# Cross attention on eight cores: the first text's column sums move from TensorE to GpSimd, and VectorE's order around the score maxima is rewritten

## The chip, the cores and the metric

One Trainium2 chip, all 8 cores. Each core does two of the sixteen batches and runs the same program. The time is device microseconds of the slowest core; a verdict goes by the median of several executions. Engines in the profile: PE is TensorE, PEld its weight loads, ACT is ScalarE, DVE is VectorE, POOL is GpSimd, SP is the queue that issues most transfers.

## The reference, cut to what matters

```python
text_p  = H_l @ W_text  + b_text           # (16, 512, 512) @ (512, 512)
audio_p = H_a @ W_audio + b_audio          # (16, 512, 384) @ (384, 512)
Q = layer_norm(text_p,  g1, beta1)         # over the last axis
K = layer_norm(audio_p, g2, beta2)
alpha = softmax(Q @ K.T / sqrt(512))
H = (alpha @ audio_p) @ W_out + b_out
out = layer_norm(H + H_l, g_out, beta_out)
```

## The kernel before

A core holds two batches, called 0 and 1. Both projections are computed transposed: hidden columns on the 128 partitions in four chunks of 128, the 512 sequence rows along the free axis. So the sum over the hidden columns that a layer norm needs is a sum over chunks and then over partitions. The mean is already zero, because the weights and biases are centred beforehand; only the sum of squares is needed.

Each fp32 product is made of three matmuls on rounded halves: hi x hi, hi x lo, lo x hi. So every operand has a `hi` made by ScalarE (or by a casting transfer) and a `lo` made by VectorE as the rest. V is never formed: `alpha` multiplies the raw context, and the result multiplies `W_audio @ W_out`.

One side (`text` or `audio`) of one batch goes through these steps, chunk by chunk:

- `add_bias`: PSUM plus bias column into `raw`. ScalarE does chunks 0 to 2 of the text, VectorE chunk 3. The semaphore is `biased`.
- `square` (ScalarE): `raw` squared into `squares`.
- `add_square` (VectorE): chunks 1, 2 and 3 of `squares` are added into chunk 0, one after the other. The semaphore is `added`.
- The sum over partitions: for the audio, GpSimd's `partition_all_reduce` from `squares[0]` into `squares[1]`; for the text, TensorE multiplies `squares[0]` by a matrix of ones into a PSUM bank (`sum_text_squares`, L328).
- `inverse_deviation` (ScalarE): `Ln` and then `Exp` with -0.5, into `stats`, a PSUM bank.
- `norm` (VectorE, L785): `raw` times gamma times `stats`.
- `normed_hi` (ScalarE, L533) and `normed_lo` (VectorE, L792).

The order is written out by hand for each engine; every engine runs its list strictly in order and waits on semaphores. TensorE's list in the stretch that matters is: text projection of batch 0 (L298); text projection of batch 1, first two output chunks; the ones product of text 0 (L328); the other two output chunks; the scores of batch 0 for four tiles of 128 rows; the transposes of the probabilities of tiles 0 to 2 (L366); the ones product of text 1; the transposes of tile 3; then the products of probabilities and context, which need all transposes.

Between scores and transposes a tile passes VectorE's `score_max` (a maximum over 512 columns, L798, and a small scaling, L800) and ScalarE's `exps` (L538). VectorE's list of before around them, after the norms and low parts of text 0, is: squares of audio 1 added; bias of the last chunk of text 1; and then the four `score_max`, with two `context_lo0`, the squares of text 1, the four norms of audio 1 and one low part of it between them. ScalarE takes the inverse deviation of audio 1 after `exps(0, 0)`.

GpSimd's list is: the reduction of audio 0, the reduction of a residual row, three transfers, then two accumulating transfers (`add_residual`), which wait for the rows of x, then the reduction of audio 1.

Of the kernel before, what the change touches and what calls it, by code (L numbers as in the profile page):

```python
# [14 lines left out]
def cross_attention(nc, x_rows, x_cols, ctx_rows, ctx_cols, w_text, w_audio, w_audio_t, w_out, vectors, b_out,  # L15
# [30 lines left out]
    with ctx:  # L46
# [102 lines left out]
        s_cThi_first = sem("cT_hi_first_chunk_made")  # L149
# [3 lines left out]
        class Side:  # L153


            def __init__(self, name, inT, in_hi, in_lo, w_hi, w_lo, chunks, raw, squares, hi, lo, bias, g, beta,
# [15 lines left out]
                     BETA2, (S, R), (S[3], S[3]))  # L172
# [70 lines left out]
        def _(pe):  # L243
# [80 lines left out]
            def sum_text_squares(b):  # L324

                pe.wait_ge(text.biased, done(b, KH, KH - 1))
                pe.wait_ge(text.added, done(b, KH - 1, KH - 2))
                nc.tensor.matmul(text.stats[b][:, :], ones[:, :], text.squares[:, 0, :], start=True,  # L328
                                 stop=True).then_inc(text.summed, 1)
# [40 lines left out]
            def transpose_probs0(t):  # L370

                pe.wait_ge(s_exp, t + 1)
                for j in range(T):
                    if t == 0:
                        pe.wait_ge(text.biased, done(1, KH, j))
                    if t == 0 and j == 3:
                        pe.wait_ge(audio.normed, 2 * KH)
                    transpose_prob(t, j)
# [61 lines left out]
            sum_text_squares(0)  # L440
# [7 lines left out]
            sum_text_squares(1)  # L448
# [31 lines left out]
        def _(act):  # L480
# [34 lines left out]
            def square(side, b, c):  # L515
                act.wait_ge(side.biased, done(b, KH, c))
                nc.scalar.activation(side.squares[:, c, :], side.raw[b][c], ACT.Square).then_inc(side.squared, 1)  # L517

            def inverse_deviation(side, b):

                sums = audio.squares[:, 1, :] if side is audio else text.stats[b][:, :]
                act.wait_ge(side.summed, done(b, 1, 0))
                if b and side is audio:
                    act.wait_ge(text.biased, 2 * KH)
# [138 lines left out]
            for c in range(KH):  # L663
# [14 lines left out]
            normed_hi(audio, 1, 0)  # L678
            exps(0, 2)
            normed_hi(audio, 1, 1)  # L680
            normed_hi(audio, 1, 2)
# [3 lines left out]
            normed_hi(audio, 1, 3)  # L685
# [41 lines left out]
        def _(dve):  # L727
# [28 lines left out]
            def add_bias(side, b, c):  # L756

                dve.wait_ge(side.product_made, done(b, KH, c))
                if c == 2 or side is text:
                    dve.wait_ge(side.biased, done(b, KH, c - 1))  # L760
# [8 lines left out]

            def add_squares(side, b, cs=range(1, KH)):  # L770
# [3 lines left out]
            def add_square(side, b, c):  # L774

                dve.wait_ge(side.squared, done(b, KH, c))
                if c > 1:
                    dve.wait_ge(side.added, done(b, KH - 1, c - 2))
# [364 lines left out]
```

## Time and profile before

| | |
|---|---|
| median of 2 runs | 137.75 us (137.69 to 137.8) |
| the profiled execution | 137.0 us |
| its span (slowest core, core 4) | 134.5 us; the eight cores 134.0 to 134.5 us |
| busy share of the span | PE 94%, PEld 78%, DVE 68%, ACT 61%, POOL 26% |
| share of the chain that ended last | PE 91%, DMA 2%, ACT 2%, DVE 1% |
| granted TensorE clock, mean of core 4 | 0.825 of full speed |

The span runs from the first to the last instruction of a core; the time of an execution has some 2.5 us more around it. The chain that ended last is followed back from the last instruction to what released each step; time that TensorE holds there is time that only fewer or faster TensorE instructions, or a shorter wait of TensorE, can save.

### The profile page before, as it was taken

To read this page: it belongs to the slowest core of one execution; us is meant where nothing else is said; L and a number is where in the kernel's file an instruction comes from. 1 tells how busy PE (TensorE), PEld (TensorE's weight loads), DVE (VectorE), ACT (ScalarE), POOL (GpSimd) and SP (SyncE) were. 2 spreads that over 40 slices of the span, in tenths; PEclk is the share of its full clock that TensorE was granted. 3 is DMA by queue.
4 is the path that set the end of the run, shared out by engine and by line. 5 is a ranking of instruction groups with operands and counts; after the bars stand their busy time and mean duration, and the time that the engine had idled before them with its cause. 6 is when DMAs were issued, how large, how long until landed. Compare 5 with 4: busy or idle time off the path is not lost.

```text
span 134.5 us, 1534 instructions; the slowest of 8 cores (134.0 to 134.5 us)
## 1 busy us (share of the span) xinstructions
PE 126.7 (94%) x509; PEld 105.3 (78%) x509; DVE 91.3 (68%) x154; ACT 82.0 (61%) x169; POOL 35.3 (26%) x35
## 2 busy tenths in 40 slices
PE   7799999999999999999999899999999999999930
PEld 7688888888888887888888588888888988888920
DVE  0527995989999277699999869658422683223781
ACT  3468829999995460796365867760764613833560
POOL 2002000099600061003500000100599100683520
PEclk9998888888888888888888888888888888888887
DMA  3999999998399919992000099370002200022224
GB/s 105 203 292 302 298 208 298 379 287 325 102 272 269 306 37 183 193 194 51 0 0 0 11 77 172 135 232 2 0 0 78 78 0 5 0 78 78 78 78 156
DMA packets 8118, 18.71 MB, mean 139 GB/s; under 512 B 944, under 2 KB 1712, under 8 KB 7728
## 3 DMA queue, kind: packets, MB, share of 16 engines
q1 hardware_dynamic: 6336, 13.52, 34.5%
q0 software_dynamic: 1632, 4.98, 17.5%
q10 hardware_dynamic: 144, 0.13, 0.3%
q8 instruction: 4, 0.07, 0.2%
q14 instruction: 2, 0.02, 0.0%
HBM read 14.43 MB, written 2.10 MB: 123 GB/s over the span
## 4 chain that ended last, share of the span: by engine, by line
PE 91%; DMA 2%; ACT 2%; DVE 1%; issue 0%; DVEq 0%; ACTq 0%
PE bank L253 37%; PE bank L279 14%; PE bank L419 12%; PE bank L298 9%; PE bank L345 7%; PE bank L366 3%; DMA k_raw<-in_w_audio 2%; PE bank L474 2%; PE bank L328 2%; PE bank L399 1%; PE bank L400 1%; PE bank L321 1%; PE bank L317 1%; PE bank L403 1%; PE bank L318 1%; ACT wa_hi L490 1%
## 5 line engine op out<-in xcount | busy, mean ns | idle before, releaser
L1024 POOL PARTITION_ALL_REDUCE k_squares<-k_squares x2 | 6.5, 3246 | 26.4 <-DVE k_squares L779 26.4
L538 ACT ACTIVATE probs<-bank,s_bias 128x512 f32<-128x512 f32 x8 | 5.5, 688 | 12.5 <-DVE s_bias L800 12.4
L731 DVE TENSOR_TENSOR cT_lo<-bank,cT_hi 128x512 fp32r<-128x512 f32 x6 | 4.1, 691 | 8.9 <-ACT cT_hi L482 8.9
L419 PE MATMUL bank<-wv_hi,cT_hi 128*128 128x512 f32 x21 | 9.2, 437 | 0.0
L419 PE MATMUL bank<-wv_hi,cT_lo 128*128 128x512 f32 x21 | 9.1, 433 | 0.0
L419 PE MATMUL bank<-wv_lo,cT_hi 128*128 128x512 f32 x21 | 9.1, 433 | 0.0
L798 DVE TENSOR_REDUCE s_max<-bank 128x1 f32<-128x512 f32 x8 | 5.5, 687 | 5.2 <-PE bank L253 5.1
L253 PE MATMUL bank<-pT_lo,c_hi 128*128 128x512 f32 x20 | 8.7, 433 | 0.0
L253 PE MATMUL bank<-pT_hi,c_hi 128*128 128x512 f32 x20 | 8.7, 433 | 0.0
L253 PE MATMUL bank<-pT_hi,c_lo 128*128 128x512 f32 x20 | 8.7, 433 | 0.0
L1067 POOL TENSOR_TENSOR y<-y,cT_in 128x512 f32<-128x512 f32 x4 | 5.1, 1283 | 10.5 <-ACT y L568 10.5
L533 ACT ACTIVATE qT_hi<-q_raw,cols 128x512 fp32r<-128x512 f32 x8 | 5.6, 723 | 3.0 <-DVE q_raw L785 3.0
L785 DVE SCALAR_TENSOR_TENSOR q_raw<-q_raw,cols,bank 128x512 f32<-128x512 f32 x8 | 5.6, 740 | 2.0 <-ACT bank L528 2.0
L253 PE MATMUL bank<-xT_lo,qT_hi 128*128 128x512 f32 x16 | 6.9, 433 | 0.0
L253 PE MATMUL bank<-kT_hi,qT_hi 128*128 128x512 f32 x16 | 6.9, 433 | 0.0
L253 PE MATMUL bank<-xT_hi,qT_hi 128*128 128x512 f32 x16 | 6.9, 433 | 0.0
L253 PE MATMUL bank<-xT_hi,qT_lo 128*128 128x512 f32 x16 | 6.9, 433 | 0.0
L253 PE MATMUL bank<-kT_hi,qT_lo 128*128 128x512 f32 x16 | 6.9, 433 | 0.0
L253 PE MATMUL bank<-kT_lo,qT_hi 128*128 128x512 f32 x16 | 6.9, 433 | 0.0
L1038 POOL DMA_DIRECT2D c_hi<-in_ctx_rows x2 | 1.2, 576 | 20.2 <-PE bank L253 20.2
L1029 POOL TENSOR_TENSOR c_lo<-c_in,c_hi 128x384 fp32r<-128x384 f32 x4 | 3.9, 1002 | 9.1 <-issue 9.1
L779 DVE TENSOR_TENSOR q_squares<-q_squares 128x512 f32<-128x512 f32 x6 | 5.8, 959 | 0.4 <-ACT q_squares L517 0.2
(168 smaller groups left out, 371.1 us busy)
## 6 DMA issues: line engine op xcount, KB each, us to landing
c_in<-in_ctx_rows SPq DMA_DIRECT2D x2, 768.0 KB, 9.9
c_hi<-in_ctx_rows POOLq DMA_DIRECT2D x2, 768.0 KB, 7.2
y<-in_w_out SPq DMA_DIRECT2D x4, 256.0 KB, 8.3
q_raw<-in_w_text SPq DMA_DIRECT2D x4, 256.0 KB, 11.2
xT_in<-in_x_cols SPq DMA_DIRECT2D x4, 256.0 KB, 11.2
probs<-in_x_cols SPq DMA_DIRECT2D x4, 256.0 KB, 11.7
y<-in_x_rows SPq DMA_DIRECT2D x1, 1024.0 KB, 10.2
pT_hi<-in_x_cols POOLq DMA_DIRECT2D x1, 1024.0 KB, 7.2
```

The source lines that it names most:

```text
L253: last = nc.tensor.matmul(psum, l, r, start=(k == 0 and n == 0), stop=(k == chunks - 1 and n == 2))
L279: last = nc.tensor.matmul(audio.banks[b][c][:, :], l, r, start=(k == 0 and n == 0), stop=(k == KD - 1 and n == 2))
L298: last = nc.tensor.matmul(R[c][:, :], l, r, start=(k == 0 and n == 0), stop=(k == KH - 1 and n == 2))
L345: last = nc.tensor.matmul(S[i][:, :], l, r, start=(k == 0 and n == 0), stop=(k == KH - 1 and n == 2))
L419: last = nc.tensor.matmul(R[t][:, :], l, r, start=(k == 0 and n == 0), stop=(k == KD - 1 and n == 2))
L533: nc.scalar.activation(side.hi[b][c], side.raw[b][c], ACT.Identity, bias=cols[:, side.beta, c:c + 1]).then_inc(side.hi_made, 1)
L538: nc.scalar.activation(probs[:, t, :], scores_bank[b][t][:, :], ACT.Exp, scale=SCALE, bias=s_bias[:, t:t + 1], accum_out=p_sum[:, t:t + 1] ...
L779: nc.vector.tensor_tensor(side.squares[:, 0, :], side.squares[:, 0, :], side.squares[:, c, :], ALU.add).then_inc(side.added, 1)
L785: nc.vector.scalar_tensor_tensor(out=side.raw[b][c], in0=side.raw[b][c], scalar=cols[:, side.g, c:c + 1], in1=side.stats[b][:, :], op0=ALU ...
L798: nc.vector.reduce_max(s_max[:, t:t + 1], scores_bank[b][t][:, :], AX.X).then_inc(s_smax, 1)
L1024: nc.gpsimd.partition_all_reduce(audio.squares[:, 1, :], audio.squares[:, 0, :], P, bass.bass_isa.ReduceOp.add).then_inc(audio.summed, 1)
L1067: nc.gpsimd.tensor_tensor(y0[:, t, :], y0[:, t, :], go_row, ALU.mult).then_inc(s_yg, 1)
```

## The change

- The ones product of text 0 leaves TensorE. GpSimd reduces the squares of text 0 with `partition_all_reduce`, ahead of the reduction of audio 1, and both now stand ahead of the two `add_residual` transfers. ScalarE reads the result from `squares[1]`.
- For text 0, VectorE biases chunk 3 as soon as its product is there (it no longer waits for ScalarE's third bias) and squares it itself; ScalarE squares chunks 0 to 2. VectorE's sum starts with chunks 0 and 3.
- VectorE's list: all low parts of audio 0 come ahead of that; the squares of audio 1 are added right behind those of text 0, ahead of the norms of text 0; the norms and low parts of text 0 alternate; the four norms of audio 1 come right behind them, ahead of the bias of text 1's last chunk and of the first `score_max`; two squares of text 1, all four `context_lo0` and three low parts of audio 1 stand between the four `score_max`.
- ScalarE takes the inverse deviation of audio 1 ahead of the squares of text 1. Its result goes to `res_parts` in SBUF in place of a PSUM bank.

```diff
             project_text1(1)
-            sum_text_squares(0)
             project_text1(2)
...
+            def square_last_of_text0():
+                c = KH - 1
+                dve.wait_ge(text.product_made, KH)
+                nc.vector.tensor_scalar(text.raw[0][c], text.banks[0][c][:, :], bias_cols[:, text.bias, c:c + 1],
+                                        None, ALU.add).then_inc(s_biased3, 1)
+                dve.wait_ge(s_biased3, 1)
+                nc.vector.tensor_tensor(text.squares[:, c, :], text.raw[0][c], text.raw[0][c], ALU.mult).then_inc(s_squared3, 1)
+            def add_squares_of_text0():
+                for c in range(KD):
+                    dve.wait_ge(text.squared, c + 1)
+                    if c == 0:
+                        dve.wait_ge(s_squared3, 1)
+                    else:
+                        dve.wait_ge(text.added, c)
+                    nc.vector.tensor_tensor(text.squares[:, 0, :], text.squares[:, 0, :],
+                                            text.squares[:, KH - 1 if c == 0 else c, :], ALU.add).then_inc(text.added, 1)
...
             add_bias(text, 1, 1)
             add_bias(text, 1, 2)
+            inverse_deviation(audio, 1)
             for c in range(KH):
                 square(text, 1, c)
             exps(0, 0)
-            inverse_deviation(audio, 1)
+            normed_hi(audio, 1, 0)
+            normed_hi(audio, 1, 1)
             exps(0, 1)
...
-            normed_lo(audio, 0, 1)
-            add_biases(text, 0, (3,))
-            add_squares(text, 0)
-            normed_lo(audio, 0, 2)
-            normed_lo(audio, 0, 3)
-            context_lo0(0)
-            context_lo0(1)
-            for c in range(KD):
-                norm(text, 0, c)
+            for c in range(1, KH):
+                normed_lo(audio, 0, c)
+            square_last_of_text0()
+            add_squares_of_text0()
+            add_squares(audio, 1)
+            norm(text, 0, 0)
+            norm(text, 0, 1)
             normed_lo(text, 0, 0)
+            norm(text, 0, 2)
+            normed_lo(text, 0, 1)
             norm(text, 0, 3)
-            for c in range(1, KH):
-                normed_lo(text, 0, c)
-            add_squares(audio, 1)
+            normed_lo(text, 0, 2)
+            normed_lo(text, 0, 3)
+            for c in range(KH):
+                norm(audio, 1, c)
             add_biases(text, 1, (3,))
             add_squares(text, 1, (1,))
             score_max(0, 0)
+            add_squares(text, 1, (2, 3))
+            context_lo0(0)
+            score_max(0, 1)
+            context_lo0(1)
+            normed_lo(audio, 1, 0)
             context_lo0(2)
+            score_max(0, 2)
+            normed_lo(audio, 1, 1)
             context_lo0(3)
-            add_squares(text, 1, (2,))
-            score_max(0, 1)
-            for c in range(2):
-                norm(audio, 1, c)
-            score_max(0, 2)
-            for c in (2, 3):
-                norm(audio, 1, c)
-            add_squares(text, 1, (3,))
-            normed_lo(audio, 1, 0)
+            normed_lo(audio, 1, 2)
             score_max(0, 3)
-            normed_lo(audio, 1, 1)
-            normed_lo(audio, 1, 2)
             inverse_sums(0)
...
             finish_residual_row()
+            sum_squares(text, 0)
+            sum_squares(audio, 1)
             add_residual(0)
             add_residual(1)
-            sum_audio_squares(1)
```

## Rows read from the trace of the kernel before

**Rows 1.** Chain that ended last, 52 to 73 us: start us, us, what.

```profile
52.55 1.05 PE bank L328 x2
53.60 18.91 PE bank L253 x72
```

**Rows 2.** Instructions of PE and PEld in order of time, with idle before them.

```profile
45.03 1.22 PE L298 MATMUL bank<-xT_hi,wt_lo 128*128 128x512 f32 x4
...
74.96 0.70 PE L366 MATMUL bank<-ident,probs 128*128 128x128 f32 x4
...
74.86 0.39 PEld L366 LDWEIGHTS bank<-ident,probs 128*128 128x128 f32 x3 [0.73 <-ACT probs L538]
```

**Rows 3.** VectorE in order of time, 47 to 67 us.

```profile
47.45 0.75 DVE L763 TENSOR_SCALAR q_raw<-bank,bias_cols 128x512 f32<-128x512 f32 x1 [2.73 <-ACT q_raw L554]
...
54.95 2.06 DVE L785 SCALAR_TENSOR_TENSOR q_raw<-q_raw,cols,bank 128x512 f32<-128x512 f32 x3 [1.99 <-ACT bank L528]
...
60.24 2.27 DVE L779 TENSOR_TENSOR k_squares<-k_squares 128x512 f32<-128x512 f32 x3
...
65.31 0.68 DVE L798 TENSOR_REDUCE s_max<-bank 128x1 f32<-128x512 f32 x1
66.03 0.15 DVE L800 TENSOR_SCALAR s_bias<-s_max 128x1 f32<-128x1 f32 x1
66.11 1.03 DVE L731 TENSOR_TENSOR c_lo<-c_in,c_hi 128x384 fp32r<-128x384 f32 x2
67.05 0.69 DVE L779 TENSOR_TENSOR q_squares<-q_squares 128x512 f32<-128x512 f32 x1
67.65 0.68 DVE L798 TENSOR_REDUCE s_max<-bank 128x1 f32<-128x512 f32 x1
```

**Rows 4.** ScalarE in order of time, 45 to 58 us.

```profile
45.50 1.84 ACT L554 ACTIVATE q_raw<-bank,bias_cols 128x512 f32<-128x512 f32 x3 [3.28 <-PE bank L298]
47.23 2.19 ACT L517 ACTIVATE q_squares<-q_raw 128x512 f32<-128x512 f32 x4
53.64 0.66 ACT L525 ACTIVATE bank<-bank,consts 128x512 f32<-128x512 f32 x1 [4.22 <-PE bank L328]
...
55.73 2.04 ACT L533 ACTIVATE qT_hi<-q_raw,cols 128x512 fp32r<-128x512 f32 x3 [0.81 <-DVE q_raw L785]
```

**Rows 5.** GpSimd's reductions in order of time.

```profile
30.25 3.39 POOL L1077 PARTITION_ALL_REDUCE res_sum<-res_parts  x1
...
62.61 3.24 POOL L1024 PARTITION_ALL_REDUCE k_squares<-k_squares  x1 [11.60 <-DVE k_squares L779]
```

**Rows 6.** VectorE's instructions beside those reductions, in order of time.

```profile
29.81 0.74 DVE L736 SCALAR_TENSOR_TENSOR wt_lo<-q_raw,w_mean,wt_hi 128x512 fp32r<-128x512 f32 x1
30.47 2.73 DVE L731 TENSOR_TENSOR xT_lo<-xT_in,xT_hi 128x512 fp32r<-128x512 f32 x1
...
62.43 0.75 DVE L763 TENSOR_SCALAR q_raw<-bank,bias_cols 128x512 f32<-128x512 f32 x1
63.09 2.31 DVE L779 TENSOR_TENSOR q_squares<-q_squares 128x512 f32<-128x512 f32 x1
```

**Rows 7.** VectorE and ScalarE at the last score tile, in order of time.

```profile
73.12 0.68 DVE L798 TENSOR_REDUCE s_max<-bank 128x1 f32<-128x512 f32 x1
...
74.03 0.69 ACT L538 ACTIVATE probs<-bank,s_bias 128x512 f32<-128x512 f32 x1 [1.37 <-DVE s_bias L800]
74.61 0.19 ACT L538 ACTIVATION_READ_ACCUMULATOR probs<-bank,s_bias 128x1 f32 x1
```

**Rows 8.** The second residual transfer (median us to landing), and ScalarE's first use of it.

```profile
xT_in<-res_sum POOLq DMA_DIRECT2D x1, 1024.0 KB, 13.8
...
86.28 0.62 ACT L573 ACTIVATE k_squares<-xT_in 128x512 f32<-128x512 f32 x1
```

**Rows 9.** Stretches of core 4: busy us by engine (PE, PEld, DVE, ACT, POOL), PEclk, DMA.

```profile
8.00:10.00 2.00, 2.00 (x11) 1.65 (x10) 0.16 (x1) 1.42 (x4) 0.00 (x0) 1.00 0.92 295
...
74.00:76.00 2.00, 1.66 (x7) 0.66 (x5) 1.47 (x4) 1.48 (x4) 0.00 (x0) 0.81 0.00 0
```

More of the change, by code:

```diff
@@ L322, in project_text1, with sum_text_squares1 @@
                 last.then_inc(text.product_made, 1)
[L324 to L328, printed above, removed]
+            def sum_text_squares1():
+                pe.wait_ge(text.biased, KD + KH)
+                pe.wait_ge(text.added, done(1, KH - 1, KH - 2))
+                nc.tensor.matmul(text.stats[1][:, :], ones[:, :], text.squares[:, 0, :], start=True,
                                  stop=True).then_inc(text.summed, 1)
@@ L374, in transpose_probs0 @@
                     if t == 0:
-                        pe.wait_ge(text.biased, done(1, KH, j))
-                    if t == 0 and j == 3:
-                        pe.wait_ge(audio.normed, 2 * KH)
+                        pe.wait_ge(text.biased, KD + j + 1)
                     transpose_prob(t, j)
@@ L758, in add_bias @@
                 dve.wait_ge(side.product_made, done(b, KH, c))
-                if c == 2 or side is text:
-                    dve.wait_ge(side.biased, done(b, KH, c - 1))
+                if side is text:
+                    dve.wait_ge(text.biased, KD + c)
+                elif c == 2:
+                    dve.wait_ge(side.biased, done(b, KH, 1))
                 if b and side is text:
@@ L774, in add_square @@
             def add_square(side, b, c):
-                dve.wait_ge(side.squared, done(b, KH, c))
-                if c > 1:
-                    dve.wait_ge(side.added, done(b, KH - 1, c - 2))
+                if side is text:
+                    dve.wait_ge(text.squared, KD + c + 1)
+                    if c > 1:
+                        dve.wait_ge(text.added, done(1, KH - 1, c - 2))
+                else:
+                    dve.wait_ge(audio.squared, done(b, KH, c))
+                    if c > 1:
+                        dve.wait_ge(audio.added, done(b, KH - 1, c - 2))
                 nc.vector.tensor_tensor(side.squares[:, 0, :], side.squares[:, 0, :], side.squares[:, c, :],
@@ L1020, in add_square, with sum_squares @@
                                         ALU.add).then_inc(side.added, 1)
-            def sum_audio_squares(b):
-                pool.wait_ge(audio.added, done(b, KH - 1, KH - 2))
-                nc.gpsimd.partition_all_reduce(audio.squares[:, 1, :], audio.squares[:, 0, :], P,
-                                               bass.bass_isa.ReduceOp.add).then_inc(audio.summed, 1)
+            def sum_squares(side, b):
+                pool.wait_ge(side.added, done(b, KH - 1, KH - 2))
+                nc.gpsimd.partition_all_reduce(side.squares[:, 1, :], side.squares[:, 0, :], P,
+                                               bass.bass_isa.ReduceOp.add).then_inc(side.summed, 1)
             def rest(lo, whole, hi, hi_made, hi_at, made):
@@ L1073, in scale1 @@
                 nc.gpsimd.tensor_tensor(y_scaled[:, t, :], y_of[1][:, t, :], go_row, ALU.mult).then_inc(s_yg1, 1)
-            sum_audio_squares(0)
+            sum_squares(audio, 0)
             pool.wait_ge(s_resparts, KH)
```

25 lines of the change are left out of this document (14 added, 11 removed).

## The prediction

> **What bounds the kernel now.** I read the chain that ended last first. TensorE holds 91% of it, so the end moves only with TensorE: by work it loses, and by waits it gets. The reader should see in [rows 1] that its stream from 52 to 73 us has no hole: the ones product of text 0 and 72 matmuls right behind it. One ones product holds the stream for 1.05 us.
>
> Then I read TensorE and its weight loads in order of time around the transposes of tile 3 [rows 2]. The weight load (it loads the probabilities) waits for ScalarE's `exps(0, 3)` and starts at 74.86, 0.06 us after that has ended (74.61 + 0.19 = 74.80, [rows 7]). The matmul starts at 74.96, right behind the ones product. So before the change the softmax of tile 3 comes just in time, with next to no slack. This is the point to watch: whatever TensorE saves ahead of it is kept only if VectorE's `score_max(0, 3)`, at 73.12 [rows 7], moves forward as well.
>
> So the third view is VectorE in order of time [rows 3, 7]. From 54.95 to 73.12 its list runs nearly without a hole. The change rewrites that list, and the rest is a matter of adding it up.
>
> **TensorE loses** one ones product: 1.05 us [rows 1], all on its stream. Its wait for the sum goes too; before, it held nothing up.
>
> **Pitches on VectorE.** A two-input instruction with a scalar (norm, low part, bias) takes 0.66 us from start to start: (2.06 - 0.74) / 2 in [rows 3]. An add costs 0.60 (67.05 to 67.65), or (2.27 - 0.69) / 2 = 0.79 when the next one waits for it. `score_max` costs 0.80 (65.31 to 66.11), and its bias is ready 0.72 + 0.15 = 0.87 after its start. A `context_lo0` costs 0.47, half of 67.05 - 66.11 = 0.94 [rows 3]; I use 0.48.
>
> **The sum of text 0.** The fourth product chunk is there at 45.03 + 1.22 = 46.25 [rows 2]. VectorE had been idle for 2.73 us before its bias at 47.45 [rows 3]; the two low parts of audio 0 moved ahead fit in there (2 x 0.66 from 44.72, to 46.05). Bias from 46.28 to 47.03, square (0.69, as an add) to 47.75. ScalarE's first square ends at about 47.87 (start 47.23, [rows 4]; one lasts 2.19 less three pitches of 0.52, or 0.63). Three chained adds from 47.90 take 2.27 us: done at 50.17. The two adds behind the first also need ScalarE's second and third squares, at 48.4 and 48.9: no wait.
>
> GpSimd starts 0.10 after the last add (62.61 against 60.24 + 2.27, [rows 3, 5]) and takes 3.24 us. Here the change brings a conflict that the trace shows. An add at 63.09, inside such a reduction, took 2.31 us where 0.69 is usual, so it could begin at 63.09 + 2.31 - 0.69 = 64.71, which is 2.10 after the reduction's start [rows 5, 6]. The second case: reduction at 30.25, the subtraction at 30.47 let go at 32.52, after 2.27 us. There VectorE held a two-input instruction until 30.55, and the reduction lasted 3.39 in place of 3.24; yet it got ahead of the next VectorE instruction. So each waits for the other, and GpSimd gets its turn after the one instruction that is running.
>
> In the changed list the three adds of audio 1 follow at once. The first runs from 50.08 to 50.77, while GpSimd starts at 50.27. In the second case 0.30 us of overlap cost the reduction 0.15; here the overlap is 0.50, so I take 0.34 of delay, between 0 (the record shows no delay at all) and 1.94 (all three adds go first). Done at 50.27 + 3.24 + 0.34 = 53.85. The other two adds wait until 52.71 and end at 54.19; VectorE has nothing else to do then. GpSimd then reduces audio 1 from 54.29 to 57.53 and blocks two-input instructions until 56.39. Norms of the text read one of their two operands from PSUM; I let them pass, as the bias at 62.43, whose operand is in PSUM, ran its usual 0.75 there [rows 6].
>
> **Norms of text 0.** From `Ln` to the first norm were 54.95 - 53.64 = 1.31 us [rows 3, 4]. With `Ln` at 53.89 the first norm is at 55.20, 0.25 later than before. In the new order: norm 55.20, norm 55.86, low 56.74 (behind ScalarE's hi, which starts 55.73 - 54.95 = 0.78 after the norm and lasts 0.72), norm 57.40, low 58.06, norm 58.72, low 59.38, low 60.26 (behind the fourth hi, 59.50 to 60.22), ready at 61.00. The first low part misses GpSimd's block by 0.35 us. TensorE starts the scores at 53.60 + 24 x 18.91 / 72 - 1.05 = 58.85 and wants the fourth low part nine matmuls later, at 61.21: no wait.
>
> **The norms of audio 1, moved ahead.** ScalarE has bias 1 and 2 of text 1 behind the fourth hi (60.12 and 60.69, pitch (1.84 - 0.69) / 2 = 0.58, [rows 4]), then the `Ln` at 61.27; GpSimd's sum has been there since 57.53. So the norms of audio 1 can start at 61.27 + 1.31 = 62.58. VectorE has nothing between 60.92 and 62.58, and behind it stand the bias of text 1's last chunk, for which ScalarE's fourth square and `exps(0, 0)` wait, and all four `score_max`. I price this idle time at 1.7 us.
>
> **From there to `score_max(0, 3)`** VectorE alone sets the pace: four norms 2.64, bias 0.66, add 0.60, max 0.80, adds 0.79 and 0.60, context 0.48, max 0.80, context 0.48, low 0.66, context 0.48, max 0.80, low 0.66, context 0.48, low 0.66. Sum 11.59, so the fourth maximum starts at 74.17. Its wait for the scores is no bound: TensorE has them at about 71.5. Before it started at 73.12; it is 1.05 us later. Against the old list, the adds of audio 1 are gone from this stretch and the blocked add too, but two context parts, two low parts and the idle time have come in.
>
> **The sum.** Bias ready 75.04, `exps(0, 3)` 75.08 and over 0.77 later [rows 7], at 75.85; weight load 75.91; transposes 76.01, against 74.96. TensorE could have been there at 73.91. It saves 1.05 and waits 2.10 (partly already ahead of tile 2's transposes). **Net: +1.05 us.** Behind it the chain is as before: ScalarE and VectorE are free for the probabilities.
>
> **Other moves, at no cost.** The two residual transfers on GpSimd's queue move behind both reductions, to about 57.6. With 13.8 us to landing, and 0.8 us behind the first, the second is there at 72.2; ScalarE first reads it at 86.28 [rows 8]; cover 14 us. On SP's queue the wait for audio 1's third low part ends at 74.9, hardly changed. GpSimd's added waits hold back only those transfers. Statistics in SBUF make the norms of audio 1 two-input instructions; the low parts are that already, at the same 0.66, and no reduction runs then. The low part of audio 1's last chunk stands as before.
>
> The profiled execution took 137.0 us with a span of 134.5; the median of the runs is 0.75 above it. So 138.05 for such an execution, and **138.8 us** for the median, 0.8% up.
>
> **The rivals.**
>
> *The block lasts for GpSimd's whole record* (slower). Then the two adds of audio 1 end at 55.3 and the second reduction runs from 55.5 to 58.7. The first low part, due at 56.6, would start at 58.72; every step behind it moves 1.95 us, and the time is 140.8. It decides from the moment the block outlasts 2.45 us. The Trainium skill (SBUF — State Buffer, Who interferes with whom) says that the shared ports of VectorE and GpSimd are an exclusive lock held for the whole instruction. Against that length: both blocked rows let go after 2.10 and 2.27 us of a record of 3.24 and 3.39 [rows 5, 6].
>
> *All three adds go ahead of GpSimd.* The reduction ends at 55.45, the text is 1.6 us later than forecast: 140.4. Against it: the reduction at 30.25 got ahead of a queued instruction, and between chained adds VectorE leaves a gap of 0.1.
>
> *GpSimd's result is usable when the block ends*, at 52.7, not at the end of the record. Then the first norm starts at 54.1, but the block of the second reduction, up to 56.39, now catches the first low part, due at 55.45; 0.35 of 1.1 us is left: 138.5. Nothing in the trace waits for a reduction, so its true end isn't seen.
>
> *The holes free the clock* (faster). TensorE runs at 0.81 of its upper level of 2.4 GHz, and at 1.00 early on [rows 9]. If two holes of 1 us brought 1.00 back, each microsecond of matmuls would save 0.19, and from 1.05 / 0.19 = 5.5 us on the change breaks even; 10 us of it give 138.8 - 1.9 = 136.9. Against it: in the stretch from 74 to 76 us TensorE was without matmuls for 0.34 us, and the clock stayed at 0.81 [rows 9].
>
> **Chances.** Forecast 0.70 (its bounds 138.4 to 139.2, with the reduction's early end in it), whole-record block 0.08, three adds first 0.07, clock 0.07, the rest, mostly a VectorE pitch I mis-sized, 0.08. The range 137.6 to 140.5 leaves out the first rival and half of the clock's. About 2% (2.75 us) is what a measurement of this kernel can tell from no change: faster by that 0.01, slower 0.10, within 0.89.
>
> **What the profile after would show.** L328 with two matmuls fewer; a GpSimd reduction at about 50.3 and one at 54.3; one add of `k_squares` stretched to about 2.6 us; `Ln` of text at 53.9; VectorE idle before the norms of audio 1 near 62.6; the fourth `score_max` near 74.2; TensorE idle about 2 us between 72 and 76. I would be wrong if that idle time is missing (then 136.7), or if VectorE's idle stretch before 62.6 is much longer.

## The result, and the profile after

The changed kernel took 138.68 us (median of 20 runs, 138.14 to 139.48) against 137.46 (19 runs, 136.89 to 139.02) in the same series: ratio 1.007, 95% interval 1.0039 to 1.0102. So it is about 1 us slower (1.2 between the medians), less than the 2% that a verdict asks for. The profiled execution took 138.14 us with a span of 135.7 on core 4, against 137.0 and 134.5.

TensorE's own stream is 0.14 us later in this execution well ahead of the change (its text projection, L299, starts at 33.62, against 33.48 for L298), so 0.14 has to be taken off each start below before it is compared with a forecast.

The chain that ended last tells at once that something has changed: 91% of it was TensorE's before. By engines, in the profile of the changed kernel:

```profile
PE 72%; DVE 13%; ACT 6%; POOL 3%; issue 3%; DVEq 0%; ACTq 0%; POOLq 0%
```

The chain now leaves TensorE at 45.6 us, for the sum of text 0, and comes back to it at the transposes of tile 3 (76.20). In between it runs through GpSimd's reduction, `Ln`, the norms and VectorE's list. TensorE in order of time at that end (start, us, engine, line, what; in brackets the idle time before it and what ended it):

```profile
58.83 0.43 PE L254 MATMUL bank<-kT_hi,qT_hi 128*128 128x512 f32 x1
...
71.69 1.22 PE L367 MATMUL bank<-ident,probs 128*128 128x128 f32 x8
73.63 0.75 PE L367 MATMUL bank<-ident,probs 128*128 128x128 f32 x4 [0.71 <-ACT probs L540]
74.20 1.23 PE L329 MATMUL bank<-q_squares,ones 128*128 128x512 f32 x2
76.20 0.75 PE L367 MATMUL bank<-ident,probs 128*128 128x128 f32 x4 [0.78 <-ACT probs L540]
```

The first row is the start of the scores, the second the start of the transposes. In the kernel before, the same view has the transposes at:

```profile
72.33 1.75 PE L366 MATMUL bank<-ident,probs 128*128 128x128 f32 x12
```

So they start 0.64 us earlier now, or 0.78 with the offset. That is the ones product saved (1.05), less about a quarter of a microsecond that TensorE loses in the scores: these take 12.86 us from 58.83 on, where 48 of the 72 matmuls of [rows 1] take 12.61. The last row starts 1.24 us behind the old one (74.96, [rows 2]). The two holes of 0.7 to 0.8 us are the new wait for the softmax. They cost 1.88 us in all (4.51 us from the first transposes to those of tile 3, against 2.63), more than the holes show, because in an unbroken stream the rows overlap (the ones product starts at 74.20, 0.18 ahead of 73.63 + 0.75). The list of TensorE's waits shows nothing else that is new:

```profile
PE bank L367 <- ACT probs L540: 1.5, 2, 0.8
```

What the softmax waited for is VectorE. Its list in order of time, to be read against [rows 3, 7]:

```profile
46.43 0.75 DVE L778 TENSOR_SCALAR q_raw<-bank,bias_cols 128x512 f32<-128x512 f32 x1 [0.22 <-PE bank L299]
...
50.25 4.13 DVE L808 TENSOR_TENSOR k_squares<-k_squares 128x512 f32<-128x512 f32 x3
55.41 1.41 DVE L814 SCALAR_TENSOR_TENSOR q_raw<-q_raw,cols,bank 128x512 f32<-128x512 f32 x2 [1.03 <-ACT bank L530]
...
62.89 2.08 DVE L814 SCALAR_TENSOR_TENSOR cT_in<-cT_in,cols,res_parts 128x512 f32<-128x512 f32 x3 [1.67 <-ACT res_parts L530]
...
74.47 0.68 DVE L827 TENSOR_REDUCE s_max<-bank 128x1 f32<-128x512 f32 x1
```

The three adds of audio 1 take 4.13 us in place of 2.27: two of them stand behind GpSimd's reduction. The norms of audio 1 come after 1.67 us of idle time, and the fourth maximum is at 74.47, against 73.12. GpSimd's two reductions and ScalarE's `Ln` and last `exps`:

```profile
50.43 3.60 POOL L1051 PARTITION_ALL_REDUCE q_squares<-q_squares  x1 [13.95 <-DVE q_squares L791]
54.47 3.24 POOL L1051 PARTITION_ALL_REDUCE k_squares<-k_squares  x1 [0.43 <-DVE k_squares L808]
```

```profile
54.07 0.69 ACT L527 ACTIVATE bank<-q_squares,consts 128x512 f32<-128x512 f32 x1 [5.01 <-POOL q_squares L1051]
...
75.96 0.19 ACT L540 ACTIVATION_READ_ACCUMULATOR probs<-bank,s_bias 128x1 f32 x1
```

The granted clock of this core did not react to the holes: it is 0.81 in every stretch from 72 to 80 us. The one that answers to [rows 9] (busy us of PE, PEld, DVE, ACT, POOL, then PEclk and DMA):

```profile
74.00:76.00 2.00, 1.43 (x5) 0.43 (x3) 1.30 (x3) 0.81 (x3) 0.00 (x0) 0.81 0.00 0
```

The experiments below ran on other chips, where TensorE was granted more than 0.81. On the second and third of them single cores drop to a lower granted clock from one execution to the next, and the slowest core sets the time, so there I compare traces of cores whose mean granted clock is 0.95 or more, a ratio is formed only from executions without such a drop, and medians of all executions stand beside.

### The profile page after: what moved, and what is told of

Same layout as the page of the kernel before. It is cut to its first block, busy times and chain, and to the rows that moved or that the text cites. A ratio compares the mean times of both kernels' runs of the same rounds, so it can differ in the third digit from the quotient of the medians.

```text
span 135.7 us, 1531 instructions; the slowest of 8 cores (132.8 to 135.7 us)
## 1 busy us (share of the span) xinstructions
PE 127.3 (94%) x507; PEld 105.8 (78%) x507; DVE 93.0 (69%) x155; ACT 81.8 (60%) x168; POOL 38.5 (28%) x36
## 4 chain that ended last, share of the span: by engine, by line
PE 72%; DVE 13%; ACT 6%; POOL 3%; issue 3%; DVEq 0%; ACTq 0%; POOLq 0%
PE bank L254 21%; PE bank L280 14%; PE bank L418 12%; PE bank L299 9%; PE bank L346 7%; PE bank L426 3%; POOL q_squares L1051 3%; ACT q_raw L556 2%; PE bank L367 2%; DVE s_max L827 2%; PE bank L472 2%; DVE xT_lo L821 2%; DVE q_squares L791 2%; DVE qT_lo L821 2%; DVE q_raw L814 2%
## 5 line engine op out<-in xcount | busy, mean ns | idle before, releaser
L1051 POOL PARTITION_ALL_REDUCE q_squares<-q_squares x1 | 3.6, 3605 | 13.9 <-DVE q_squares L791 13.9
L367 PEld LDWEIGHTS bank<-ident,probs 128*128 128x128 f32 x32 | 4.2, 155 | 3.1 <-ACT probs L540 2.8
```

The lines of the kernel that those rows point to most:

```text
L367: last = nc.tensor.transpose(S[j][:, t * P:(t + 1) * P], probs[:, t, j * P:(j + 1) * P], ident[:, :])
L1051: nc.gpsimd.partition_all_reduce(side.squares[:, 1, :], side.squares[:, 0, :], P, bass.bass_isa.ReduceOp.add).then_inc(side.summed, 1)
```

## The experiments

My theory: the ones product is really saved, and VectorE's order up to the fourth score maximum gives back about twice as much (the idle time ahead of the norms of audio 1, and the work put between the maxima). The main rival: GpSimd's slower sum is what costs.

### First chip: granted clock 0.89 to 0.92, the kernel before at 131.4 us (18 runs, 130.97 to 132.01)

**The ones product back on TensorE (e1_ones_back).** The changed kernel, with only the sum of text 0 taken back:

```diff
             project_text1(1)
+            sum_text_squares0()
             project_text1(2)
...
             finish_residual_row()
-            sum_squares(text, 0)
             sum_squares(audio, 1)
```

> The changed kernel with the ones product of text 0 back on TensorE, all lists otherwise as changed. Theory (VectorE's list up to the fourth score maximum sets the end, TensorE only waits there): the 1.05 us of work that come back fill TensorE's hole; the logarithm of text 0 starts about 0.35 us earlier, the fourth maximum near 74.1 us, TensorE idles about 0.7 us instead of 1.5, and the time is 0.3 us below the changed kernel, ratio to before about 1.005. Rival 1 (TensorE's own work still sets the end): 1.05 us above the changed kernel, ratio about 1.015. Rival 2 (GpSimd's reduction and its block of VectorE are what costs): the whole loss goes, ratio 1.000.

Measured: 132.68 us (6 runs), ratio 1.0093 (1.0066 to 1.012). The kernel loses without GpSimd's sum of text 0 as well, and more than the 1.005 of the theory. The changed kernel itself did not run on this chip, so the two can't be compared here. VectorE on core 0:

```profile
53.93 1.41 DVE L822 SCALAR_TENSOR_TENSOR q_raw<-q_raw,cols,bank 128x512 f32<-128x512 f32 x2 [1.42 <-ACT bank L538]
...
61.42 2.08 DVE L822 SCALAR_TENSOR_TENSOR cT_in<-cT_in,cols,res_parts 128x512 f32<-128x512 f32 x3 [1.67 <-ACT res_parts L538]
...
73.00 0.68 DVE L835 TENSOR_REDUCE s_max<-bank 128x1 f32<-128x512 f32 x1
```

From the first norm to the fourth maximum there are 19.07 us, against 19.06 in the changed kernel and 18.17 before [rows 3, 7]: the new list alone makes this stretch 0.9 us longer, with the same 1.67 us of idle time in it. TensorE's holes are there too, 1.7 us in all where 0.7 was expected:

```profile
PE bank L374 <- ACT probs L548: 1.7, 2, 1.0
```

**The context parts in the idle time (e2_ctx_in_hole).** The changed kernel with the four `context_lo0` between the last low part of text 0 and the norms of audio 1:

```diff
             normed_lo(text, 0, 3)
+            for t in range(T):
+                context_lo0(t)
             for c in range(KH):
                 norm(audio, 1, c)
...
-            context_lo0(0)
             score_max(0, 1)
-            context_lo0(1)
             normed_lo(audio, 1, 0)
-            context_lo0(2)
             score_max(0, 2)
             normed_lo(audio, 1, 1)
-            context_lo0(3)
             normed_lo(audio, 1, 2)
             score_max(0, 3)
```

> The changed kernel with one edit on VectorE: all four low parts of the context stand between the low parts of text 0 and the norms of audio 1, where VectorE idles 1.67 us, and none between the maxima. Theory (VectorE's list sets the end, its idle time before the norms of audio 1 included): 4 x 0.48 = 1.92 us leave the stretch behind, 0.16 of it comes back because the hole is too short, the fourth maximum comes near 72.7 us, transposes of tile 3 near 74.4; 1.76 us below the changed kernel, ratio to before about 0.996. Rival (GpSimd's reduction is what costs, or the hole is filled by something the records do not show): as the changed kernel, ratio 1.007.

Measured: 131.44 us (12 runs), ratio 0.9997 (0.9974 to 1.002). The rival with 1.007 falls; the theory's 0.996 isn't reached either. VectorE on core 0:

```profile
60.76 1.96 DVE L733 TENSOR_TENSOR c_lo<-c_in,c_hi 128x384 fp32r<-128x384 f32 x4
62.63 2.07 DVE L814 SCALAR_TENSOR_TENSOR cT_in<-cT_in,cols,res_parts 128x512 f32<-128x512 f32 x3
...
72.31 0.68 DVE L827 TENSOR_REDUCE s_max<-bank 128x1 f32<-128x512 f32 x1
```

The idle time is gone, and from the first norm (55.03) to the fourth maximum there are 17.28 us in place of 19.06: 1.78 shorter. What is left of the loss is in TensorE's waits:

```profile
PE bank L254 <- DVE qT_lo L821: 1.6, 3, 0.8
PE bank L367 <- ACT probs L540: 1.0, 2, 0.7
```

The first of these has no place in the theory: at this clock TensorE reaches the scores before VectorE has the low parts of text 0. I had priced that wait at nothing.

**GpSimd's sum alone (e3_gpsimd_only).** The kernel before, with only the sum of text 0 moved:

```diff
             project_text1(1)
-            sum_text_squares(0)
             project_text1(2)
...
             finish_residual_row()
+            sum_squares(text, 0)
             add_residual(0)
             add_residual(1)
-            sum_audio_squares(1)
+            sum_squares(audio, 1)
```

> The kernel before with one part of the change alone: text 0 is summed by GpSimd, ahead of the residual transfers; all of VectorE's and ScalarE's orders as before. Theory (the end is set by VectorE's list, counted from the first norm of text 0): the reduction starts at 50.8, loses about 0.35 us to a low part of audio 0 that is running, the first norm of text 0 comes 0.8 us later than before, and since the list behind it has no hole, the fourth maximum too: 0.8 us above before, ratio about 1.006; the 1.05 us saved on TensorE turn into a wait. Rival (only the new order of VectorE's list costs; the sum on GpSimd is a gain by itself): 1.05 us below before, ratio 0.992.

Measured: 132.49 us (6 runs), ratio 1.0085 (1.0057 to 1.0114). The rival (0.992) falls and the theory's 1.006 lies in the interval: this half loses by itself too, though it saves a ones product. GpSimd and VectorE on core 0:

```profile
49.80 3.67 POOL L1025 PARTITION_ALL_REDUCE q_squares<-q_squares  x1 [13.25 <-DVE q_squares L780]
```

```profile
49.62 3.39 DVE L793 SCALAR_TENSOR_TENSOR kT_lo<-k_raw,cols,kT_hi 128x512 fp32r<-128x512 f32 x2
...
54.84 2.06 DVE L786 SCALAR_TENSOR_TENSOR q_raw<-q_raw,cols,bank 128x512 f32<-128x512 f32 x3 [0.89 <-ACT bank L529]
...
73.01 0.68 DVE L799 TENSOR_REDUCE s_max<-bank 128x1 f32<-128x512 f32 x1
```

Two low parts take 3.39 us where two take 1.41 otherwise, so GpSimd blocks this instruction as well, when both its large operands are in SBUF (`k_raw` and `kT_hi`). And the old list has no slack: from the first norm to the fourth maximum there are 18.17 us, to the hundredth as before, so whatever delays the first norm reaches the end of that list in full. TensorE meets the delay at another place than in the changed kernel. Its hole is not ahead of the transposes of tile 3 but inside those of tile 0, whose fourth one waits, in the old order, for the last norm of audio 1:

```profile
PE bank L366 <- DVE k_last L786: 2.1, 1, 2.1
```

That norm stands behind the first norm in the same list. By how much the first norm is later than in the kernel before isn't measured: no trace of that kernel was taken on this chip.

**Maxima first (e4_maxima_first).** The changed kernel with both sums where they are, and the end of VectorE's list rewritten; ScalarE takes the inverse deviation of audio 1 after `exps(0, 0)` again:

```diff
             normed_lo(text, 0, 3)
-            for c in range(KH):
-                norm(audio, 1, c)
             add_biases(text, 1, (3,))
-            add_squares(text, 1, (1,))
             score_max(0, 0)
-            add_squares(text, 1, (2, 3))
+            add_squares(text, 1)
+            score_max(0, 1)
+            norm(audio, 1, 0)
+            norm(audio, 1, 1)
             context_lo0(0)
-            score_max(0, 1)
+            score_max(0, 2)
+            norm(audio, 1, 2)
+            norm(audio, 1, 3)
             context_lo0(1)
-            normed_lo(audio, 1, 0)
             context_lo0(2)
-            score_max(0, 2)
-            normed_lo(audio, 1, 1)
+            score_max(0, 3)
             context_lo0(3)
-            normed_lo(audio, 1, 2)
-            score_max(0, 3)
+            for c in range(KD):
+                normed_lo(audio, 1, c)
```

> The changed kernel with another order around the maxima: VectorE does bias 3 of text 1, the first maximum, the squares of text 1, the second maximum, two norms of audio 1, one context part, the third maximum, two norms, two context parts, the fourth maximum, and everything else behind it; ScalarE takes the squares of text 1 and the first exponential ahead of the inverse deviation of audio 1. Theory: the fourth maximum then waits only for its scores, near 71.6 to 71.9 us, TensorE has no hole before the transposes of tile 3, and the 1.05 us are kept: ratio to before 0.992 to 0.994. Rival (the later first norm or GpSimd's block costs by itself): ratio 1.000 or above.

Measured: 130.56 us (7 runs), ratio 0.9932 (0.9906 to 0.9957): the theory's range is met, and here this version beats the kernel before. VectorE and TensorE on core 6:

```profile
56.21 1.41 DVE L814 SCALAR_TENSOR_TENSOR q_raw<-q_raw,cols,bank 128x512 f32<-128x512 f32 x2 [1.03 <-ACT bank L530]
...
71.85 0.69 DVE L827 TENSOR_REDUCE s_max<-bank 128x1 f32<-128x512 f32 x1
```

```profile
71.64 1.75 PE L367 MATMUL bank<-ident,probs 128*128 128x128 f32 x12
73.22 1.23 PE L329 MATMUL bank<-q_squares,ones 128*128 128x512 f32 x2
74.27 0.62 PE L367 MATMUL bank<-ident,probs 128*128 128x128 f32 x4
```

15.64 us from the first norm to the fourth maximum in place of 19.06, and the transposes of tile 3 follow the ones product with no hole. TensorE's one new wait is again that for the low parts of text 0 (1.4 us in all). So on this chip the new list loses with the sum on TensorE (e1), GpSimd's sum loses with the old list (e3), and the same GpSimd sum gains with another list: the order of VectorE's list, with ScalarE's to match, decides whether the saving is kept. What this order gives without GpSimd's sum was not measured on this chip.

### Second chip: granted clock up to 1.00, the kernel before at 131.28 us (11 runs, 125.47 to 137.59)

**The changed kernel again, and the kernel before again (e5_changed_again, e6_before_again).** No edit.

> The changed kernel itself, unaltered, beside the other runs of this call, as their base. By theory its loss against before is the wait of TensorE for VectorE's list; that list is not slower or faster with TensorE's clock, so on a chip that grants a higher clock the loss is the same or larger in us (ratio 1.007 to 1.013), and by a rival that puts the loss in TensorE's own stream it would shrink with the clock (1.005 to 1.006).

> The kernel before, unaltered, one look for a profile on the chip of this call. Where the clock is higher, theory expects TensorE to wait for the fourth score maximum in this kernel too, since its softmax of tile 3 came with no slack at a clock of 0.81; a rival that puts no limit in VectorE's list expects no wait.

Measured: the changed kernel 136.89 us (8 runs, 132.23 to 138.8), some 4% above the kernel before in the medians; the argument rests on two cores with nearly the same clock instead. Core 4 of the changed kernel, and core 4 of the kernel before:

```profile
core 4: 127.1 us, clock 0.978
```

```profile
core 4: 121.6 us, clock 0.991
```

These are 5.5 us, where the first series showed 1. VectorE on core 4 of the changed kernel:

```profile
44.63 0.74 DVE L778 TENSOR_SCALAR q_raw<-bank,bias_cols 128x512 f32<-128x512 f32 x1
...
53.56 1.41 DVE L814 SCALAR_TENSOR_TENSOR q_raw<-q_raw,cols,bank 128x512 f32<-128x512 f32 x2 [1.03 <-ACT bank L530]
...
72.61 0.68 DVE L827 TENSOR_REDUCE s_max<-bank 128x1 f32<-128x512 f32 x1
```

and on core 4 of the kernel before:

```profile
43.55 0.73 DVE L763 TENSOR_SCALAR q_raw<-bank,bias_cols 128x512 f32<-128x512 f32 x1
...
49.23 2.06 DVE L785 SCALAR_TENSOR_TENSOR q_raw<-q_raw,cols,bank 128x512 f32<-128x512 f32 x3 [0.49 <-ACT bank L528]
...
67.40 0.68 DVE L798 TENSOR_REDUCE s_max<-bank 128x1 f32<-128x512 f32 x1
```

The bias of the fourth chunk has no bracket in either: the product is there before VectorE is. At 0.81 VectorE had idled 2.73 us ahead of it [rows 3], and in that idle time the prediction hid two low parts. Here they push the bias back by 1.08 us. The square and the rest bring the end of the text's adds to 48.48 against 46.47, 2.0 later; GpSimd's sum in place of the ones product brings the first norm to 4.3 later, and the fourth maximum comes 5.2 later. TensorE meets the delay already at the scores. On core 4 of the changed kernel:

```profile
55.99 0.47 PE L254 MATMUL bank<-kT_hi,qT_hi 128*128 128x512 f32 x1 [3.77 <-DVE qT_lo L821]
```

The kernel before has no such wait at the scores. It does wait at the transposes at this clock, as was expected for the softmax, and longer for the last norm of audio 1 (core 4):

```profile
PE bank L366 <- DVE k_last L785: 1.8, 1, 1.8
...
PE bank L366 <- ACT probs L538: 0.7, 1, 0.7
```

So VectorE's list holds TensorE up there before the change too, with 2.5 us; in the changed kernel the waits for the low parts and the softmax are 6.9 us on core 4. Behind the hole the granted clock fell. Stretches of that core:

```profile
50.00:54.00 4.00, 2.22 (x10) 1.50 (x8) 2.87 (x3) 1.27 (x2) 3.56 (x2) 1.00 0.00 0
54.00:58.00 4.00, 1.68 (x5) 1.10 (x6) 3.87 (x7) 2.82 (x5) 4.00 (x3) 0.84 0.08 14
58.00:62.00 4.00, 4.00 (x15) 2.97 (x14) 2.20 (x4) 3.97 (x8) 0.40 (x1) 0.73 1.11 186
```

Mixed values such as 0.73 are stretches in which part runs at the upper level (2.4 GHz) and part at the lower (1.2 GHz): on this core the matmuls of 512 columns start 0.43 us apart at 58.30 and 0.23 apart from 60.33 on. From 57.31 to 60.05 six of them took 2.74 us where six take 1.36 at the upper level, so I estimate that some 1.4 of the 5.5 us is the clock.

The first trace of the changed kernel shows it as well, on a core other than the slowest. Core 6 ran at 1.00 from 46 to 54 us there, and its waits are

```profile
PE bank L254 <- DVE qT_lo L821: 3.8, 1, 3.8
PE bank L367 <- ACT probs L540: 2.8, 2, 1.7
```

It didn't set the time, because its higher clock brought it to the end at 132.8 us all the same.

**The context parts behind the adds of audio 1 (e7_ctx_behind_adds).** Two-input instructions put where GpSimd's second reduction runs, to see how long it blocks them:

```diff
             add_squares(audio, 1)
+            for t in range(T):
+                context_lo0(t)
             norm(text, 0, 0)
...
-            context_lo0(0)
             score_max(0, 1)
-            context_lo0(1)
             normed_lo(audio, 1, 0)
-            context_lo0(2)
             score_max(0, 2)
             normed_lo(audio, 1, 1)
-            context_lo0(3)
```

> The changed kernel with the four low parts of the context right behind the adds of audio 1, where VectorE waits for the text's statistics and GpSimd starts the reduction of audio 1; they read two operands from SBUF. Theory (a reduction keeps VectorE's two-input instructions out for about 2.1 us from its own start on the port): the first low part runs, the second waits until about 2.3 us after the reduction's start, the first norm of text 0 comes 2.7 us later, the list behind it is 1.9 us shorter, the time is 0.8 us above the changed kernel. Rival, the lock for the whole record of 3.24 us: the second low part waits 1.1 us longer and the time is 1.9 to 2.0 us above the changed kernel. Rival without a block for such instructions: the low parts end at about 56.1, the first norm is 0.7 us late, and the time is 1.2 us below the changed kernel.

Measured: 132.05 us (6 runs, 131.23 to 139.88). The forecast of 0.8 us above the changed kernel can't be judged: that kernel's executions ranged from 132.23 to 138.8 on this chip. TensorE's wait for the low parts of text 0 grew to 7.3 us on core 4. What the run does settle is the length of the block. GpSimd and VectorE on core 4:

```profile
54.60 3.47 POOL L1049 PARTITION_ALL_REDUCE k_squares<-k_squares  x1 [0.43 <-DVE k_squares L808]
```

```profile
54.42 4.00 DVE L733 TENSOR_TENSOR c_lo<-c_in,c_hi 128x384 fp32r<-128x384 f32 x4
58.35 1.39 DVE L814 SCALAR_TENSOR_TENSOR q_raw<-q_raw,cols,bank 128x512 f32<-128x512 f32 x2
```

Four parts end at 58.42. The last three need 2 x 0.47 + 0.55 = 1.49, so the second one began at 56.93, which is 2.33 us after the reduction's start and 1.14 before its end. A block for the whole record would have put it at 58.07; no block at all, at 54.9.

**Both sums of the text on GpSimd (e8_both_sums).** Maxima first, and the ones product of text 1 moved as well; the statistics of audio 1 go back to a PSUM bank:

```diff
-            sum_text_squares1()
             transpose_probs0(T - 1)
...
             add_residual(1)
+            sum_squares(text, 1)
             context_hi(1)
```

> The kernel with the maxima first, and text 1 summed by GpSimd as well, so that TensorE has no ones product at all; the statistics of audio 1 go back to a PSUM bank so that its norms do not meet the third reduction. Theory: TensorE loses another 1.05 us at a clock of 0.81; the transposes of tile 3 now wait some 0.4 us for the fourth maximum's exponentials, since these take 1.95 us from the last scores and the transposes of three tiles only 1.57; 0.6 to 0.7 us below the kernel with the maxima first, ratio to before 0.987 to 0.989. Rival (VectorE's list is the bound again at the fourth maximum, or the third reduction stops it): no better than the kernel with the maxima first, 0.993.

Measured: 129.21 us (6 runs, 128.91 to 136.59), below the median of the kernel before and 3% above its fastest. Maxima first did not run on this chip, so the forecast step against it is open until the next one. TensorE's waits on core 4:

```profile
PE bank L254 <- DVE qT_lo L822: 4.5, 1, 4.5
...
PE bank L367 <- ACT probs L541: 0.8, 1, 0.8
```

The second product is saved, and 0.8 us of it turns into a hole at the transposes (1.0 to 1.1 us on the other cores), where 0.4 was expected. The large wait is the one from the sum of text 0.

### Third chip: granted clock up to 1.00, the kernel before at 131.45 us (17 runs, 125.96 to 137.95)

**The changed kernel, the order alone, maxima first, and both sums (e9_changed_base, e10_order_alone, e11_maxima_first_base, e12_both_sums_base).** These were to run at the 0.81 of the first series; the chip granted more. Three of them are those of e5, e4 and e8. The order alone is maxima first with the ones product of text 0 back on TensorE:

```diff
             project_text1(1)
+            sum_text_squares0()
             project_text1(2)
...
-            sum_squares(text, 0)
             sum_squares(audio, 1)
```

> The changed kernel, as the base of this call. At a granted clock of 0.81: ratio to before 1.007, by VectorE's list. At a higher clock, as the fifth run showed, TensorE reaches the scores before the text is normed, waits some us more and can fall to half its clock: ratio 1.02 to 1.05. By a rival that takes the loss for TensorE's own work the ratio does not grow with the clock.

> The kernel with the maxima first, and the ones product of text 0 back on TensorE: the new order without the sum on GpSimd. Theory at a clock of 0.81: TensorE was without a hole before, so the order alone gives back only the hole of about 0.4 us it cannot have at the transposes and nothing else: ratio 0.998 to 1.000, and the kernel with the maxima first stays 0.006 to 0.008 below it. At a higher clock the text is normed 0.3 to 2 us earlier without the reduction, and the two kernels come close to each other. Rival (the order alone is the gain and the sum on GpSimd is worth nothing): the same ratio as the kernel with the maxima first at 0.81 too.

> The kernel with the maxima first, beside the others on one chip. Theory: 2.1 us below the changed kernel at a clock of 0.81 (its hole of 2.1 us in the stream goes), ratio to before 0.992 to 0.994. Rival: the gain seen in the fourth run came from that chip's clock; then no more than 1.000 here.

> The kernel with the maxima first and both text sums on GpSimd, beside the others on one chip. Theory at 0.81: 0.6 to 0.7 us below the kernel with the maxima first, ratio 0.987 to 0.989; the hole before the transposes of tile 3 is 0.4 us. At a higher clock the hole is longer (1.07 us in the eighth run) and the step smaller, 0.3 to 0.5 us. Rival (VectorE's list is the bound again): no step.

Measured, medians: changed 136.83 us (8 runs), maxima first 129.01 (8), both sums 128.95 (6), order alone 127.8 (14). Against the kernel before: order alone 1.0093 (1.0006 to 1.0179), maxima first 1.0198 (1.0157 to 1.024), both sums 1.0227 (1.0148 to 1.0306). These ratios rest on only two executions of the kernel before, 125.96 and 126.19 us; the medians of all executions point the other way for these three, which is not explained here. Maxima first is again far ahead of the changed kernel, but by its ratio it is now slower than the kernel before. So its 0.992 to 0.994 was met at the clock of the first chip and is missed here. Both sums bring no step against maxima first, where 0.3 to 0.5 us was expected: the transposes wait 1.0 to 1.1 us more for the softmax (e12), about what a ones product costs (1.05 at 0.81). Order alone is about 1% ahead of maxima first (127.8 against 129.01), so here GpSimd's sum is a loss with this list too.

The longest wait of the kernels with GpSimd's sum for text 0 is the same: TensorE stands 4.5 us for the first low part of text 0 with maxima first and with both sums (core 1 of each), and 4.2 us in two waits on a core of the changed kernel at 0.98.

With the ones product back, on core 5, the wait is shorter and at another place:

```profile
PE bank L329 <- DVE q_squares L799: 2.6, 1, 2.6
```

Now TensorE waits for the sum itself, since VectorE makes the fourth square and two low parts ahead of it. That hole was 1.9 us on cores 3 and 4; on core 3 the clock stayed at 1.00 behind it, on core 4 it was 0.72 from 50 to 54 us. What both sums and the order alone do at 0.81 stays open: they did not run at that clock. By these ratios, no version that ran beats the kernel before at every clock.

## Why the prediction was right or wrong, point by point

Starts of the trace after are given less 0.14 us.

- **TensorE's saving.** Forecast 1.05 us, all on its stream. Held: the scores started 58.69, against 72.33 - 12.61 = 59.72 before, so 1.03 earlier. At the transposes 0.78 of it was left, because of the wait at the scores (below).
- **GpSimd's delay and record.** Forecast a delay of 0.34 and an end at 53.85; measured a record of 3.60 in place of 3.24, so 0.36, and an end at 53.89. That all three adds go ahead is refuted. So is a result that can be used when the block ends: `Ln` started at 54.07, 0.04 after the end of the record.
- **The block.** Forecast: two adds let go 2.44 us after the reduction's start (52.71 - 50.27). The stretched row ends at 54.38; less a second add of 0.79 and a third of 0.69 it gives 52.90, 2.47 after 50.43. The whole-record rival is refuted here and in e7. The Trainium skill (SBUF — State Buffer, Who interferes with whom) names the contention that is seen here, a VectorE instruction with two SBUF inputs against a GpSimd instruction that reads SBUF. It also says that whoever comes first holds the shared ports for the whole instruction, and there the measurement differs and decides: 2.1 us of a record of 3.24. That norms which read one large operand from PSUM pass held: two ran their usual 1.41 us from 55.41 on, inside the second reduction.
- **No wait of TensorE for the low parts.** This missed. In the first trace TensorE lost about 0.25 us at the third and fourth low part (60.48 and 61.36 us); it cost nothing in the end, because the wait at the transposes took it up. The forecast margin of 0.21 us (61.00 against 61.21) was misread: the chain's piece that begins at 53.60 put the old start of the scores at 59.90, and by the order in time it is 59.72, which leaves 0.03. And the margin rested on matmuls at 0.81. At higher clocks the same term was 0.6 to 1.7 us in all (e2 and e4 on the first chip, 1.6 and 1.4 on the cores shown) and 3.8 to 4.9 (second and third chip, the kernels with GpSimd's sum, without e7).
- **The idle time ahead of the norms of audio 1.** Forecast 1.7; measured 1.67.
- **The stretch to the fourth maximum.** Forecast 11.59 us; from 62.89 to 74.47 it took 11.58. The maximum was at 74.33 against a forecast of 74.17: the 0.16 came in before, from the first norm (0.07) and the steps behind it.
- **The net.** Forecast +1.05 at the transposes, 1.05 saved and 2.10 waited; measured 1.24 less 0.14, or 1.10: 1.05 saved, 0.25 lost at the scores and 1.88 at the transposes. The median rose by 1.22 in its series. That the level of 138.8 met 138.68 so closely is in part luck: the kernel before was 0.29 faster in the long series than in the two runs that the forecast started from.
- **The holes free the clock.** Refuted on the slowest core of the first series (0.81 in and around the holes), and with the wrong sign at higher clocks: behind the hole of 3.8 us the clock fell.
- **What was missing.** I took 0.81 as a property of the kernel and costed the two low parts and the square of text 0 at nothing, covered by 2.73 us of VectorE's idle time [rows 3]. That cover is TensorE's slowness. Where the clock is 1.00 it is gone: the text's adds end 2.0 us later and the first norm starts 4.3 us later, against 0.3 at 0.81, and the change costs 5.5 us in place of 1.

At 0.81 the cause is read from the trace after: the chain runs through the steps that were forecast, and their sizes were met within 0.2 us, save the wait at the scores. On the first chip e2 and e4, both with GpSimd's sum, show what VectorE's order is worth: with the idle time filled no loss is measured, and with the maxima first there is a gain. GpSimd's sum is not harmless by itself either: with the old list it loses (e3, as forecast), and the new list loses without it (e1). How the loss of the changed kernel splits between the two on that chip stays open, as it did not run there. Not tried: maxima first with the low parts of audio 0 left behind the sum, which would give the cover back at 1.00.

## What to carry to other kernels

Work taken off the engine that bounds a kernel is a gain only up to the next point where another engine hands it something: find that point first (here a weight load 0.06 us behind the last softmax), and add up the second engine's list between the two points, in order, with its idle time. Work that waits for a late statistic doesn't belong ahead of the instructions that the bound engine waits for. And a cover that comes from the bound engine being slow is to be counted at every clock that it may run at; cores that were granted more than the slowest one show it in the same trace.

## What the runs showed of the hardware

- GpSimd's `partition_all_reduce` of 128 x 512 blocks two-input instructions of VectorE for about 2.1 us from the moment it gets its turn, not for its record. The start of the blocked instruction less the start of the reduction, less the time by which the record exceeds 3.24: 2.10 and 2.12 before [rows 5, 6], 2.11 after (2.47 - 0.36), 2.10 in e7 (2.33 - 0.23), and 2.04 in e3 (the second low part starts at 49.62 + 3.39 - 0.74 = 52.27, so 2.47 - 0.43).
- The same program was granted very different clocks: 0.82 in the mean on the slowest core of the first series, 0.89 to 0.92 on the next chip, up to 1.00 on the last two. The Trainium skill (TensorE: Matmul & The Clock Gate, Part 1: The HAM clock gate) says to budget 1.95 GHz, which is 0.81 of the upper level, for sustained matmuls on all cores; the slowest core of the first series agrees (0.81 in its windows), the last two chips don't (means of 0.99 and more, e6 and e10).
- Behind holes of 3.8 us and more in TensorE's stream the clock fell on every core of e5, e8, e9, e11 and e12. Behind holes of 1.9 to 2.6 us in one execution of e10 it fell on four cores and stayed at 1.00 on four, and of the three cores with 1.9 us one fell. At 0.81, after holes of 0.7 to 0.8 us, it stayed. What decides between these is not in the rows.
